# A five-layer leaky tanh recurrence: a reordered preparation, and x of two chunks turned by element-wise DMAs

## The chip, the cores and the metric

One core of one Trainium2 chip. TensorE multiplies, VectorE, ScalarE and GpSimd work element by element, SyncE and ScalarE issue the DMAs here. The metric is the device time of one execution in microseconds (us). The kernel before takes 862.85 us, the median of three runs (862.54 to 863.01).

## The reference

x has 2,048 rows of 256 numbers, in fp32. With five layers of width 256 and 30 steps:

```python
x_emb = x @ W_in.T + b_in
Wsc = Ws * scales[:, None, None]
h0 = zeros((5, 2048, 256))
def step(h):
    pre = concatenate([x_emb[None], h[:-1]], axis=0)
    tgt = tanh(einsum('lbi,loi->lbo', pre, Wsc) + bs[:, None, :])
    return 0.5 * h + 0.5 * tgt
y = h_final[-1] @ W_head.T + b_head      # after 30 steps, (2048, 128)
```

Layer 0 sees the same input in each step, so its target t0 is computed once.

## The kernel before

The rows of x are cut into four chunks of 512 (CH), and everything is kept transposed: 256 features are two blocks (HB) of 128 partitions, the 512 rows of a chunk lie along the free dimension. fp16 products with split operands keep fp32 accuracy: each operand has a high part (`t_hi`, `w_hi`) and a low part (`t_lo`, `w_lo`), and a product is high x high, high x low (both in `passes_hi`, L218 and L220) and low x high (`pass_lo`, L225). A product of one layer for one step is 12 matmuls of 128 x 128 x 512, accumulated in PSUM over the steps, so that h itself is never formed.

Because of the delay from layer to layer a chunk has 26 waves (25 for layers 1 and 2, whose last is made up from others). One loop over s runs through all waves of all chunks; in step s layer l works on its step s - (l - 1). The engines run this loop in parallel, each with a hand-written order, tied by semaphores: TensorE makes the products of layers 2 to 4; ScalarE makes the tanh of layers 1 to 4 (L543) and, from s = START_UP = 6 on, the high part of layer 1 (`high_part`, L561); VectorE makes the other high parts (L741), all low parts (L743), and layer 4's weighted sum (L769). Layer 1's own product, u, is the same in each step of a chunk: it is made once (`product_u`), used from PSUM twice and then kept in SBUF (`keep_u`).

For a new chunk, x is loaded as rows (`load_x`, SyncE, one buffer x_rows), turned by eight TensorE transposes (`transpose_x`, L329), split by ScalarE (`x_high`, L476) and VectorE (`x_low`, L616), multiplied with the folded weights A = W0 W_in (`product_t0`), passed through tanh (`target0`, L481), split (`split_t0`, L622) and multiplied into u. For chunk 1 this happens at s = 1 to 3, for chunks 2 and 3 in the last six waves of the chunk before (AHEAD = 6).

The preparation, once: the weights of the layers are loaded as rows; for each layer VectorE takes each row's absolute maximum, bounds it (row_guard) and cuts out its exponent (row_up, row_pow) (`row_powers`, L603 to L612); GpSimd scales the rows by it (wn_rows, L276); TensorE transposes them (`transpose_matrix`, L303); ScalarE and VectorE split them (`weight_high`, L492; `weight_low`, L630). From row_pow come the factors that undo the scaling: u_back and u_back_ramp (VectorE, L689 to L692), col_back and seven tables back (GpSimd, L279 and L282). A = W0 W_in is two groups of four products (L368), with the transposes of the first chunk between them. A chain of tiny products, the columns (`shared_columns` on TensorE, `column_input` and `column_step` on VectorE, `tanh_columns` on ScalarE, four parts), carries what is the same for all rows of x, the response to the biases in the first steps. The sum of a layer's first wave with it is L737. Bank 7 of PSUM holds the columns until layer 4 needs it.

## Time and profile before

| | |
|---|---|
| runs | 862.54, 862.85, 863.01 us |
| profiled execution | 862.79 us, of which the span is 860.9 us |
| TensorE matmul | 842.6 us busy, 98% of the span |
| VectorE | 680.0 us, 79% |
| ScalarE | 718.8 us, 84% |
| GpSimd | 9.0 us, 1% |

In the span's 40 slices of 21.5 us TensorE is at 9 tenths or more in all but the first and the last; its mean granted clock over the span is 0.995 of full. The DMA engines work mostly in the first slice. Matmuls overlap, so 0.38 us of one matmul in a row of the trace is not its cost: in the stream they start about 0.22 us apart.

### The profile page before, as it was taken

Reading aid. Unit: us, or ns where it says so; the run is one execution under the profiler, and the core shown is the slowest. Engines: PE = TensorE matmul, PEld = TensorE weight load, DVE = VectorE, ACT = ScalarE, POOL = GpSimd, SP = SyncE. Lnnn points to the kernel's source line nnn. Section 1 sums busy time; section 2 is a strip of 40 time slices with the busy share of each in tenths; the row PEclk is TensorE's granted clock in tenths of the full one; section 3 lists DMA queues with packets and bytes.
Section 4 is the critical chain, followed back from the end, with each engine's and each line's share of the span. In section 5 each row is a group of like instructions: output and inputs, shape, how many; then the busy total and the mean of one; then the engine's idle time right before and its main releaser. Section 6 shows DMA issues by size and latency. Waiting matters only on the chain.

```text
span 860.9 us, 11037 instructions
## 1 busy us (share of the span) xinstructions
PE 842.6 (98%) x4033; PEld 394.2 (46%) x4033; DVE 680.0 (79%) x764; ACT 718.8 (84%) x991; POOL 9.0 (1%) x24
## 2 busy tenths in 40 slices
PE   7899999999999999999999999999999999999996
PEld 5444444444444444444444444444444444444443
DVE  5887787787898777777888878787788887778876
ACT  3668989898787988989788898989878898898984
POOL 3000000000000000000000000000000000000000
PEclk9999999999999999999999999999999999999998
DMA  4000000000000000000000000000000000000000
GB/s 131 26 0 1 1 1 1 0 1 1 1 1 13 0 1 1 1 1 24 1 1 1 13 2 0 1 1 2 1 0 1 1 13 1 1 1 0 1 1 12
DMA packets 6364, 5.61 MB, mean 7 GB/s; under 512 B 412, under 2 KB 6312, under 8 KB 6312
## 3 DMA queue, kind: packets, MB, share of 16 engines
q1 hardware_dynamic: 6144, 4.92, 1.8%
q8 instruction: 32, 0.52, 0.3%
q14 instruction: 20, 0.16, 0.1%
q10 hardware_dynamic: 168, 0.01, 0.0%
HBM read 3.88 MB, written 1.05 MB: 6 GB/s over the span
## 4 chain that ended last, share of the span: by engine, by line
PE 95%; DVE 3%; issue 1%; ACT 1%; DMA 0%; DVEq 0%; ACTq 0%
PE ps L218 31%; PE ps L220 31%; PE ps L225 31%; DVE t_lo L743 1%; DVE t_hi L741 1%; PE ps L431 1%; DMA w_rows<-in_L_rec_Ws_dram 0%; PE ps L368 0%; PE ps L329 0%; ACT tgt L543 0%; DVE tgt L737 0%; DVE xT_lo L616 0%; DVE g L780 0%; DVE g L769 0%; DVE row_max L603 0%
## 5 line engine op out<-in xcount | busy, mean ns | idle before, releaser
L543 ACT ACTIVATE tgt<-ps,bias,back 128x512 f32<-128x512 f32 x616 | 462.4, 776 | 103.1 <-PE ps L225 101.5
L743 DVE SCALAR_TENSOR_TENSOR t_lo<-tgt,t_hi 128x1024 f16<-128x1024 f32 x308 | 377.3, 1225 | 153.7 <-ACT t_hi L561 146.1
L218 PE MATMUL ps<-t_hi,w_hi 128*128 128x512 f16 x1248 | 473.8, 380 | 4.4 <-DVE t_hi L741 1.7
L220 PE MATMUL ps<-t_hi,w_lo 128*128 128x512 f16 x1248 | 473.7, 380 | 0.0
L225 PE MATMUL ps<-t_lo,w_hi 128*128 128x512 f16 x1248 | 370.9, 379 | 0.2 <-DVE t_lo L743 0.2
L218 PEld LDWEIGHTS ps<-t_hi,w_hi 128*128 128x128 f16 x1248 | 122.2, 98 | 151.7 <-issue 4.3
L225 PEld LDWEIGHTS ps<-t_lo,w_hi 128*128 128x128 f16 x1248 | 122.1, 98 | 148.4 <-DVE t_lo L743 1.2
L220 PEld LDWEIGHTS ps<-t_hi,w_lo 128*128 128x128 f16 x1248 | 122.3, 98 | 146.1 <-issue 0.6
L741 DVE TENSOR_SCALAR t_hi<-tgt 128x1024 f16<-128x1024 f32 x217 | 148.9, 686 | 2.9 <-ACT tgt L543 2.4
L543 ACT ACTIVATE tgt<-u_sb,bias 128x512 f32<-128x512 f32 x184 | 121.7, 710 | 0.0
L769 DVE SCALAR_TENSOR_TENSOR g<-tgt,g 128x1024 f32<-128x1024 f32 x99 | 120.6, 1218 | 1.0 <-ACT tgt L543 1.0
L561 ACT ACTIVATE t_hi<-tgt 128x1024 f16<-128x1024 f32 x91 | 95.3, 1047 | 0.1
L548 ACT ACTIVATE ps<-ps 128x1024 f32<-128x1024 f32 x36 | 36.3, 1008 | 1.1
L543 ACT ACTIVATE tgt<-ps,bias,u_back_ramp 128x512 f32<-128x512 f32 x16 | 11.6, 776 | 6.6 <-PE ps L225 6.6
L737 DVE TENSOR_SCALAR tgt<-tgt,h_col 128x512 f32<-128x512 f32 x24 | 11.0, 489 | 3.9 <-ACT tgt L543 3.6
L481 ACT ACTIVATE t<-ps,a_bias 128x512 f32<-128x512 f32 x8 | 5.1, 683 | 4.8 <-PE ps L225 4.8
L431 PE MATMUL ps<-head_lo,h_hi 128*128 128x128 f16 x32 | 6.1, 230 | 2.5 <-DVE h_lo L786 2.5
L519 ACT ACTIVATE t_col<-z_col 128x2 f32<-128x2 f32 (+1 forms) x4 | 0.8, 202 | 7.4 <-DVE z_col L639 7.4
L218 PE MATMUL ps<-xT_hi,a_hi 128*128 128x512 f32 x16 | 6.8, 426 | 0.0
L220 PE MATMUL ps<-xT_hi,a_lo 128*128 128x512 f32 x16 | 6.3, 392 | 0.0
L764 DVE TENSOR_SCALAR g<-tgt,h_col 128x512 f32<-128x512 f32 x8 | 3.5, 484 | 3.3 <-ACT tgt L543 2.9
L431 PE MATMUL ps<-head_hi,h_lo 128*128 128x128 f16 x32 | 6.2, 231 | 0.0
(85 smaller groups left out, 151.2 us busy)
## 6 DMA issues: line engine op xcount, KB each, us to landing
x_rows<-in_r_x_dram SPq DMA_DIRECT2D x4, 512.0 KB, 3.4
w_rows<-in_L_rec_Ws_dram SPq DMA_DIRECT2D x5, 256.0 KB, 5.5
out_dram<-y_sb SPq DMA_DIRECT2D x4, 256.0 KB, 2.2
w_in_rows<-in_L_rec_W_in_dram SPq DMA_DIRECT2D x1, 256.0 KB, 4.3
head_rows<-in_L_rec_W_head_dram SPq DMA_DIRECT2D x1, 128.0 KB, 5.5
b_head_all<-in_L_rec_b_head_dram SPq DMA_DIRECT2D x1, 64.0 KB, 5.1
w_scale<-in_L_rec_scales_dram ACTq DMA_DIRECT2D x1, 2.5 KB, 3.3
bias_rows<-in_L_rec_b_in_dram ACTq DMA_DIRECT2D x1, 1.0 KB
```

What stands on the lines that cost most here:

```text
L218: nc.tensor.matmul(out, weights_hi[:, k, cols], moving_hi[:, k, :], start=(start and k == 0), stop=False, skip_group_check=True)
L220: nc.tensor.matmul(out, weights_lo[:, k, cols], moving_hi[:, k, :], start=False, stop=False, skip_group_check=True)
L225: return nc.tensor.matmul(out, weights_hi[:, k, cols], moving_lo[:, k, :], start=False, stop=(k == HB - 1), skip_group_check=True)
L431: last = nc.tensor.matmul(ps[:, HEAD_BANK, n * OUT:(n + 1) * OUT], a, b, start=(k == 0 and n == 0 and j == 0), stop=(k == HB - 1 and j == ...
L481: nc.scalar.activation(t0[:, o, :], ps[:, (SETUP_BANK if c else FIRST_T0_BANK) + o, :], ACT.Tanh, bias=a_bias[:, o:o + 1]).then_inc(t0_tan ...
L543: nc.scalar.activation(tgt[l][:, parity, o, :], source, ACT.Tanh, bias=bias[:, 1 + l, o:o + 1], scale=scale).then_inc(tanh_done[l], 1)
L548: nc.scalar.mul(z, z, FOLD[w + 1]).then_inc(folded[l], 1)
L561: nc.scalar.mul(flat(t_hi[1][:, m % 2]), flat(tgt[1][:, m % 2]), T_UP[n % WAVES]).then_inc(hi_part[1], 1)
L737: last = nc.vector.tensor_scalar(t[:, o, :], t[:, o, :], h_col[:, l - 1, o:o + 1], None, ALU.add)
L741: nc.vector.tensor_scalar(t_hi[l][:, parity], t, T_UP[w], None, ALU.mult).then_inc(hi_part[l], 1)
L743: nc.vector.scalar_tensor_tensor(out=t_lo[l][:, parity], in0=t, scalar=T_UP[w], in1=t_hi[l][:, parity], op0=ALU.mult, op1=ALU.subtract).th ...
L769: nc.vector.scalar_tensor_tensor(out=g4[:], in0=t, scalar=SUM_UP[w], in1=g4[:], op0=ALU.mult, op1=ALU.add).then_inc(sum_done, 1)
```

## The change

The third and the fourth chunk of x are no longer loaded as rows. Each is fetched by two DMAs of ScalarE's queue, whose access pattern turns it: partition p of x_cols receives element p of each of 512 rows. All four are issued at s = 3. `x_high_of_columns` and `x_low_of_columns` read x_cols; the transposes of these two chunks on TensorE are gone, as are two loads on SyncE. The first and second chunk stay as they were.

The preparation is reordered:

- TensorE starts with seven products of the identity with itself. The transposes of matrix 1 stand inside the product of target 0, those of matrix 3 behind u's, those of matrix 4 behind the first product of layer 2.
- `row_powers` is taken apart. VectorE keeps the maxima, the first two guards and row_up; GpSimd makes the guards of layers 3 and 4, u_back and u_back_ramp, and makes col_back and the first factor table before it scales matrix 4, the six other tables behind that. The powers of layers 2 to 4 are one instruction. The first column operations are ahead of layer 1's maximum.
- The first wave of layer 1 is split by halves (`split_first`), and its product (`first_product`) takes it by halves.
- ScalarE makes the high part of layer 1 from the second wave on, not the seventh. It waits for two of the factor tables before the first tanh of layer 2, and for all one wave later.
- The input of the columns' second and fourth part is made earlier, x's low part for chunk 1 later; bank 7 is waited for only ahead of the half that uses it.

The diff, cut to its core and moved left:

```diff
-START_UP = 6
+HI_ON_DVE = 1
...
+x_cols = sb("x_cols", [P, 2, HB, CH])
...
+WARM_BANK, WARM_UPS = 1, 7
...
+def splits_until(l, m):
+    return m if l == 1 else m + 1
...
-        if c + 2 < NCH:
-            load_x(c + 2)
...
-    pool.wait_ge(scale_in, 16)
-    for l in range(1, L):
-        pool.wait_ge(row_pow_done[l], 2)
+    def scale_rows(l):
+        pool.wait_ge(row_up_done, l)
         pool.wait_ge(w_rows_in[l], 16)
         for o in range(HB):
...
+    def row_guards(l):
+        pool.wait_ge(row_max_done, l)
+        nc.gpsimd.tensor_scalar(row_guard[:, l, :], row_max[:, l, :], scale_down[:, l:l + 1], ROW_LEAST,
+                                ALU.mult, ALU.max).then_inc(row_guard_done[l], 1)
+    def layer_factors(p):
+        nc.gpsimd.tensor_scalar(flat(back[:, p - LEAST, 2:L, :]), flat(row_pow[:, 2:L, :].bitcast(f32)),
+                                HALF * 2.0 ** (-p - 1), None, ALU.mult).then_inc(back_done, 1)
+    pool.wait_ge(scale_in, 16)
+    pool.wait_ge(scale_down_done, 2)
+    scale_rows(1)
+    pool.wait_ge(row_pow_done, 1)
+    nc.gpsimd.tensor_scalar(u_back[:], row_pow[:, 1, :].bitcast(f32), HALF / T0_UP, None,
+                            ALU.mult).then_inc(u_back_done, 1)
+    for w in range(FROM_PSUM):
...
+    scale_rows(2)
+    row_guards(3)
+    scale_rows(3)
+    row_guards(4)
+    pool.wait_ge(row_pow_done, 2)
     nc.gpsimd.tensor_scalar(flat(col_back[:, 2:L, :]), flat(row_pow[:, 2:L, :].bitcast(f32)),
                             HALF * HALF / G_UP, None, ALU.mult).then_inc(back_done, 1)
-    for p in range(LEAST, TOP + 1):
-        nc.gpsimd.tensor_scalar(flat(back[:, p - LEAST, 2:L, :]), flat(row_pow[:, 2:L, :].bitcast(f32)),
-                                HALF * 2.0 ** (-p - 1), None, ALU.mult).then_inc(back_done, 1)
+    layer_factors(LEAST)
+    scale_rows(4)
+    for p in range(LEAST + 1, TOP + 1):
+        layer_factors(p)
...
                 passes_hi(ps[:, bank + o, :], a_hi, a_lo, xT_hi, o, k, True)
+            if c == 0 and k == 0:
+                transpose_matrix(1)
...
     pe.wait_ge(ident_ready, 1)
+    for _ in range(WARM_UPS):
+        nc.tensor.matmul(ps[:, WARM_BANK, 0:P], ident[:], ident[:], start=True, stop=True)
...
-    transpose_matrix(1)
     product_t0(0)
     pe.wait_ge(a_bias_done, 1)
     transpose_matrix(2)
-    transpose_matrix(3)
     pe.wait_ge(w_lo_done[1], 1)
     product_u(0)
-    transpose_matrix(4)
+    transpose_matrix(3)
     shared_columns(0)
+    def first_product():
+        for k in range(HB):
+            pe.wait_ge(first_hi, k + 1)
+            for o in range(HB):
+                passes_hi(ps[:, Z_BANK[2] + o, :], w_hi[:, 2], w_lo[:, 2], t_hi[1][:, 0], o, k, True)
+        for o in range(HB):
+            for k in range(HB):
+                pe.wait_ge(first_lo, k + 1)
+                last = pass_lo(ps[:, Z_BANK[2] + o, :], w_hi[:, 2], t_lo[1][:, 0], o, k)
+            last.then_inc(mm_done[2], 1)
...
-        pe.wait_ge(hi_part[l - 1], m + 1)
+        pe.wait_ge(hi_part[l - 1], splits_until(l - 1, m))
...
-        if n == 0 and l == LAST:
-            pe.wait_ge(col_y, len(COLUMNS))
...
         for o in range(HB):
+            if n == 0 and Z_BANK[l] + o == COL_BANK:
+                pe.wait_ge(col_y, len(COLUMNS))
...
-            if 0 <= n < TOTAL and not (l == 2 and i == WAVES1):
+            if (s, l) == (0, 2):
+                first_product()
+                transpose_matrix(4)
+            elif 0 <= n < TOTAL and not (l == 2 and i == WAVES1):
                 layer(l, n)
...
-            if c > 0 and i == WAVES - AHEAD:
-                transpose_x(c + 1)
-            elif c > 0 and i == WAVES - AHEAD + 2:
+            if c > 0 and i == WAVES - AHEAD + 2:
                 product_t0(c + 1)
...
+    def load_columns(c):
+        for k in range(HB):
+            act.dma_start(x_cols[:, c - 2, k, :], x[c * CH:(c + 1) * CH, k * P:(k + 1) * P].rearrange("n p -> p n"),
+                          allow_slow_non_contiguous=True).then_inc(x_cols_in[c], 16)
...
+    def x_high_of_columns(c):
+        act.wait_ge(x_cols_in[c], 16 * HB)
+        act.wait_ge(t0_mm, HB * c)
+        nc.scalar.copy(flat(xT_hi[:]), flat(x_cols[:, c - 2])).then_inc(xT_hi_done, 1)
...
     target0(0)
     weight_high(2)
-    weight_high(3)
     act.wait_ge(u_back_done, 1 + FROM_PSUM)
...
             if s == 0 and l == 1:
+                weight_high(3)
+            elif s == 1 and l == 1:
+                high_part(1)
                 weight_high(4)
-                act.wait_ge(back_done, BACKS)
+                act.wait_ge(back_done, 2)
...
                 tanh_columns(1)
+                act.wait_ge(back_done, BACKS)
...
-            if l == 2 and s >= START_UP and 0 < i < WAVES1 and s < TOTAL:
+            if l == 2 and s > HI_ON_DVE and 0 < i < WAVES1 and s < TOTAL:
                 high_part(s)
...
             target0(1)
+            for later in range(2, NCH):
+                load_columns(later)
         if 0 < c and c + 1 < NCH:
             if i == WAVES - AHEAD + 1:
-                act.wait_ge(xT_mm, c + 2)
-                x_high()
+                x_high_of_columns(c + 1)
             elif i == WAVES - AHEAD + 3:
                 target0(c + 1)
...
-    def row_powers(l):
+    def row_maxima(l):
         dve.wait_ge(w_rows_in[l], 16)
         nc.vector.tensor_reduce(row_max[:, l, :], w_rows[:, l], axis=AXES.X, op=ALU.max,
...
+    def row_guards(l):
         dve.wait_ge(row_max_done, l)
         nc.vector.tensor_scalar(row_guard[:, l, :], row_max[:, l, :], scale_down[:, l:l + 1], ROW_LEAST,
-                                ALU.mult, ALU.max).then_inc(row_guard_done, 1)
-        dve.wait_ge(row_guard_done, l)
+                                ALU.mult, ALU.max).then_inc(row_guard_done[l], 1)
+    def row_ups(l):
+        dve.wait_ge(row_guard_done[l], 1)
         nc.vector.tensor_scalar(row_up[:, l, :], row_guard[:, l, :].bitcast(i32), EXPONENT, EXPONENT,
-                                ALU.bitwise_and, ALU.bitwise_xor).then_inc(row_pow_done[l], 1)
-        nc.vector.tensor_scalar(row_pow[:, l, :], row_guard[:, l, :].bitcast(i32), EXPONENT, None,
-                                ALU.bitwise_and).then_inc(row_pow_done[l], 1)
+                                ALU.bitwise_and, ALU.bitwise_xor).then_inc(row_up_done, 1)
+    def row_powers(first, end):
+        nc.vector.tensor_scalar(flat(row_pow[:, first:end + 1, :]), flat(row_guard[:, first:end + 1, :]).bitcast(i32),
+                                EXPONENT, None, ALU.bitwise_and).then_inc(row_pow_done, 1)
...
+    def x_low_of_columns(c):
+        dve.wait_ge(xT_hi_done, c + 1)
+        nc.vector.tensor_tensor(flat(xT_lo[:]), flat(x_cols[:, c - 2]), flat(xT_hi[:]).bitcast(f32),
...
-    row_powers(1)
+    dve.wait_ge(col_t, 1)
+    column_h(1)
+    column_halves(0, 1, LAST, 1)
+    row_maxima(1)
+    row_guards(1)
+    row_ups(1)
+    row_powers(1, 1)
     a_low(0)
-    row_powers(2)
+    row_maxima(2)
     a_low(1)
     x_low(0)
     dve.wait_ge(a_mm, HB + 1)
...
     nc.vector.tensor_tensor(a_bias[:], ps[:, BIAS_BANK, A_BIAS_AT:A_BIAS_AT + HB], bias[:, 1, :],
...
-    row_powers(3)
+    row_guards(2)
+    row_ups(2)
+    row_maxima(3)
     weight_low(1)
-    row_powers(4)
-    dve.wait_ge(row_pow_done[1], 2)
-    nc.vector.tensor_scalar(u_back[:], row_pow[:, 1, :].bitcast(f32), HALF / T0_UP, None,
-                            ALU.mult).then_inc(u_back_done, 1)
-    for w in range(FROM_PSUM):
-        nc.vector.tensor_scalar(u_back_ramp[:, w, :], row_pow[:, 1, :].bitcast(f32), RAMP[w] * HALF / T0_UP, None,
-                                ALU.mult).then_inc(u_back_done, 1)
-    dve.wait_ge(col_t, 1)
-    column_h(1)
-    column_halves(0, 1, LAST, 1)
     split_t0(0)
+    row_ups(3)
     weight_low(2)
-    weight_low(3)
-    dve.wait_ge(back_done, 1)
+    row_maxima(4)
...
+    def split_first():
+        dve.wait_ge(h_col_ready, 1)
+        for o in range(HB):
+            t = tgt[1][:, 0, o, :]
+            dve.wait_ge(tanh_done[1], o + 1)
+            nc.vector.tensor_scalar(t, t, h_col[:, 0, o:o + 1], None, ALU.add).then_inc(first_add, 1)
+            dve.wait_ge(first_add, o + 1)
+            nc.vector.tensor_scalar(t_hi[1][:, 0, o, :], t, T_UP[0], None, ALU.mult).then_inc(first_hi, 1)
+        for o in range(HB):
+            dve.wait_ge(first_hi, o + 1)
+            nc.vector.scalar_tensor_tensor(out=t_lo[1][:, 0, o, :], in0=tgt[1][:, 0, o, :], scalar=T_UP[0],
+                                           in1=t_hi[1][:, 0, o, :], op0=ALU.mult,
+                                           op1=ALU.subtract).then_inc(first_lo, 1)
...
-            if s == 1 and l == 1:
-                weight_low(4)
+            if (s, l) == (0, 1):
+                split_first()
+                row_ups(4)
+                row_powers(2, 4)
+                weight_low(3)
+                dve.wait_ge(back_done, 1)
                 column_input(0)
+                continue
             if (s, l) == (1, 2):
                 column_step(0)
-            elif (s, l) == (2, 2):
+            elif (s, l) == (2, 3):
                 x_low(1)
-                column_input(1)
-                column_step(1)
-            elif (s, l) == (2, 3):
                 column_input(2)
                 column_step(2)
             elif (s, l) == (3, 4):
-                column_input(3)
                 column_step(3)
             if l < LAST:
-                split(l, n, l > 1 or n % WAVES == 0 or n < START_UP)
+                split(l, n, l > 1 or n % WAVES == 0)
             elif n < TOTAL - 1:
                 add_target(n)
             if l == 2 and n % WAVES == WAVES1 - 1:
                 last_sum(c)
+            if (s, l) == (1, 1):
+                weight_low(4)
+            elif (s, l) == (1, 2):
+                column_input(1)
+                column_step(1)
+            elif (s, l) == (2, 3):
+                column_input(3)
         if s == 0:
             dve.wait_ge(b_head_in, 16)
-        if s == START_UP:
+        if s == HEADT_AT - 2:
             scale_head()
         if s == HEADT_AT + 1:
             head_low()
...
             split_t0(1)
```

## Rows read from the trace of the kernel before

**Rows 1.** The page, first part: busy time, share of the span, instructions.
```profile
span 860.9 us, 11037 instructions
PE 842.6 (98%) x4033; PEld 394.2 (46%) x4033; DVE 680.0 (79%) x764; ACT 718.8 (84%) x991; POOL 9.0 (1%) x24
```

**Rows 2.** Windows: stretch, length, busy time and count by engine, granted clock, DMA share, GB/s.
```profile
30.00:40.00 10.00, 8.31 (x56) 4.00 (x55) 8.38 (x20) 5.84 (x11) 0.00 (x0) 0.83 0.17 53
50.00:850.00 800.00, 800.00 (x3770) 368.03 (x3769) 638.60 (x673) 693.48 (x950) 0.53 (x1) 1.00 0.01 2
```

**Rows 3.** Waits of TensorE: for whom, us in total, times, longest.
```profile
PE ps L218 <- DVE t_hi L741: 1.7, 1, 1.7
PE ps L320 <- DVE g_lo L649: 1.7, 1, 1.7
```

**Rows 4.** Timeline of TensorE in the stream: start, duration, line, operands, count.
```profile
393.85 1.04 PE L329 MATMUL ps<-ident,x_rows 128*128 128x128 f32 x8
394.72 0.38 PE L218 MATMUL ps<-t_hi,w_hi 128*128 128x512 f16 x1
...
600.87 1.04 PE L329 MATMUL ps<-ident,x_rows 128*128 128x128 f32 x8
```

**Rows 5.** Timeline of TensorE in the opening.
```profile
4.83 1.09 PE L303 MATMUL ps<-ident,w_rows 128*128 128x128 f32 x4 [4.83 <-DMA w_rows<-in_L_rec_Ws_dram]
...
8.62 1.91 PE L329 MATMUL ps<-ident,x_rows 128*128 128x128 f32 x8
10.33 1.92 PE L368 MATMUL ps<-w_full,w_in_rows 128*128 128x256 f32 x4
...
12.99 0.63 PE L303 MATMUL ps<-ident,wn_rows 128*128 128x128 f32 x4
```

**Rows 6.** Timeline of all engines, 15.5 to 21 us (in brackets: idle before, releaser).
```profile
15.54 1.09 POOL L276 TENSOR_SCALAR wn_rows<-w_rows,w_scale,row_up 128x256 f32<-128x256 f32 x2 [3.52 <-DVE row_pow L611]
16.04 1.27 ACT L481 ACTIVATE t<-ps,a_bias 128x512 f32<-128x512 f32 x2 [1.79 <-PE ps L225]
17.76 0.75 DVE L622 TENSOR_SCALAR t_hi<-t 128x512 f16<-128x512 f32 x2
18.32 0.38 PE L218 MATMUL ps<-t_hi,w_hi 128*128 128x512 f16 x1 [0.97 <-DVE t_hi L622]
19.99 1.89 POOL L282 TENSOR_SCALAR back<-row_pow 128x6 f32<-128x6 f32 x7
20.74 1.45 ACT L543 ACTIVATE tgt<-ps,bias,u_back_ramp 128x512 f32<-128x512 f32 x2 [2.47 <-PE ps L225]
```

**Rows 7.** Timeline of all engines, 21 to 48 us.
```profile
21.65 1.06 DVE L737 TENSOR_SCALAR tgt<-tgt,h_col 128x512 f32<-128x512 f32 x2 [0.54 <-ACT tgt L543]
23.47 1.23 DVE L743 SCALAR_TENSOR_TENSOR t_lo<-tgt,t_hi 128x1024 f16<-128x1024 f32 x1
...
30.92 1.01 ACT L476 CAST xT_hi<-ps 128x1024 fp32r<-128x1024 f32 x1 [0.84 <-PE ps L329]
...
34.42 2.77 ACT L543 ACTIVATE tgt<-ps,bias,back 128x512 f32<-128x512 f32 x4
...
47.60 0.38 PE L218 MATMUL ps<-t_hi,w_hi 128*128 128x512 f16 x1 [1.67 <-DVE y_col L636]
```

**Rows 8.** DMA issues; then packets of windows 2.3:2.6, 859:861, 394:402 (count, MB, engine share).
```profile
0.73 0.43 ACTq L469 DMA_DIRECT2D w_scale<-in_L_rec_scales_dram  x1
2.26 2.27 SPq L237 DMA_DIRECT2D w_rows<-in_L_rec_Ws_dram  x4
L242 SPq DMA_DIRECT2D x_rows<-in_r_x_dram x4: 368/379/462, 1.8 to 394.9; - x4
...
q10 hardware_dynamic: 25, 0.00, 3.8%
...
q1 hardware_dynamic: 528, 0.26, 43.5%
...
q1 hardware_dynamic: 528, 0.52, 19.3%
```

More of the change, by code:

```diff
@@ L27, in leaky_tanh_stack @@
     AHEAD = 6
-    START_UP = 6
+    HI_ON_DVE = 1
     HEAD_AT = LAST - 1
-    HEADT_AT = START_UP + 2
+    HEADT_AT = 8
     assert IN == H and OUT == P and LAST == 4
@@ L153, in leaky_tanh_stack @@
         x_in = sem("x_in")
+        x_cols_in = [sem(f"x_cols_in{c}") for c in range(NCH)]
         y_stored = sem("y_stored")
@@ L158, in leaky_tanh_stack @@
         row_max_done = sem("row_max_done")
-        row_guard_done = sem("row_guard_done")
-        row_pow_done = [sem(f"row_pow_done{l}") for l in range(L)]
+        row_guard_done = [sem(f"row_guard_done{l}") for l in range(L)]
+        row_up_done = sem("row_up_done")
+        row_pow_done = sem("row_pow_done")
         wn_done = [sem(f"wn_done{l}") for l in range(L)]
@@ L204, in leaky_tanh_stack @@
         first_done = sem("first_done")
+        first_add = sem("first_add")
+        first_hi = sem("first_hi")
+        first_lo = sem("first_lo")
         split_done = [None] + [sem(f"split_done{l}") for l in range(1, LAST)]
@@ L278, in _ @@
                                             ).then_inc(wn_done[l], 1)
+            def row_guards(l):
[12 more added lines that the diff above has]
+            for w in range(FROM_PSUM):
+                nc.gpsimd.tensor_scalar(u_back_ramp[:, w, :], row_pow[:, 1, :].bitcast(f32), RAMP[w] * HALF / T0_UP, None,
+                                        ALU.mult).then_inc(u_back_done, 1)
+            scale_rows(2)
[3 more added lines that the diff above has]
+            pool.wait_ge(row_pow_done, 2)
             nc.gpsimd.tensor_scalar(flat(col_back[:, 2:L, :]), flat(row_pow[:, 2:L, :].bitcast(f32)),
                                     HALF * HALF / G_UP, None, ALU.mult).then_inc(back_done, 1)
-            for p in range(LEAST, TOP + 1):
-                nc.gpsimd.tensor_scalar(flat(back[:, p - LEAST, 2:L, :]), flat(row_pow[:, 2:L, :].bitcast(f32)),
-                                        HALF * 2.0 ** (-p - 1), None, ALU.mult).then_inc(back_done, 1)
+            layer_factors(LEAST)
+            scale_rows(4)
+            for p in range(LEAST + 1, TOP + 1):
+                layer_factors(p)
             nc.gpsimd.memset(ones[:], 1.0).then_inc(head_diag_done, 1)
@@ L417, in layer @@
                     if o == 0:
-                        pe.wait_ge(split_done[l - 1], m + 1)
+                        pe.wait_ge(split_done[l - 1], splits_until(l - 1, m))
                     for k in range(HB):
@@ L534, in layer @@
                         act.wait_ge(mm_done[l], HB * n + o + 1)
-                    if o == 0 and m >= 2:
-                        act.wait_ge(sum_done if l == LAST else split_done[l], m - 1)
+                    if o == 0 and l == 1 and m == 2:
+                        act.wait_ge(first_lo, HB)
+                    elif o == 0 and m >= 2:
+                        act.wait_ge(sum_done if l == LAST else split_done[l], m - 1 if l == LAST else splits_until(l, m - 2))
                     if l == 1:
@@ L616, in x_low @@
                 nc.vector.tensor_tensor(xT_lo[:], ps[:, SETUP_BANK:SETUP_BANK + HB, :], xT_hi[:].bitcast(f32),
+                                        ALU.subtract).then_inc(xT_done, 1)
+            def x_low_of_columns(c):
+                dve.wait_ge(xT_hi_done, c + 1)
+                nc.vector.tensor_tensor(flat(xT_lo[:]), flat(x_cols[:, c - 2]), flat(xT_hi[:]).bitcast(f32),
                                         ALU.subtract).then_inc(xT_done, 1)
@@ L738, in split @@
                     last.then_inc(first_done, 1)
-                    dve.wait_ge(first_done, (n // WAVES) * (LAST - 1) + l)
+                    dve.wait_ge(first_done, (n // WAVES) * (LAST - 1) + l - 1)
                 if high_here:
                     nc.vector.tensor_scalar(t_hi[l][:, parity], t, T_UP[w], None, ALU.mult).then_inc(hi_part[l], 1)
-                dve.wait_ge(hi_part[l], m + 1)
+                dve.wait_ge(hi_part[l], splits_until(l, m))
                 nc.vector.scalar_tensor_tensor(out=t_lo[l][:, parity], in0=t, scalar=T_UP[w], in1=t_hi[l][:, parity],
@@ L839, in _ @@
                     if i == WAVES - AHEAD + 1:
-                        x_low(c + 1)
+                        x_low_of_columns(c + 1)
                     elif i == WAVES - AHEAD + 3:
```

## The prediction

> **What bounds the kernel now.** The page comes first: TensorE is busy for 842.6 us, and the span is 860.9 [rows 1]. The windows say where it is not: from 50 to 850 us its busy time equals the window, at the full clock, beside 693.48 us of ScalarE and 638.60 of VectorE; from 30 to 40 us it is busy for 8.31 of 10 and its granted clock averages 0.83 [rows 2]. TensorE's waits and the rows of its timeline name the holes of the preparation: 4.83 us for the first matrix [rows 5], 0.97 for the halves of target 0 [rows 6], 1.7 for the first half of layer 1 and 1.7 for the column halves [rows 3], 1.67 for the column input ahead of 47.60 [rows 7]. So the kernel is a preparation of 47.60 us, in which dependences set the pace, and then an unbroken TensorE stream. Two kinds of edit can shorten it: work taken out of the stream, and an earlier start of the stream. Nothing else counts, unless ScalarE, which is idle for 13% of the stream, is stopped.
>
> The profiled execution took 862.79 us, 1.9 more than its span; the median of the runs shown is 862.85. I subtract from 862.79.
>
> **Part 1, transposes out of the stream.** For the third chunk eight transposes start at 393.85 and the next product at 394.72: 0.87 us [rows 4]. The fourth chunk has eight more, from 600.87, so **1.74 us** leave a stream that is full on both sides. ScalarE's copy and VectorE's subtraction stay in their places and read SBUF instead of PSUM. No row shows the copy from SBUF; I take the 1.01 us of now [rows 7], and even half of it more or less would be covered by ScalarE's idle share. This part holds only if the four new DMAs neither stop ScalarE nor land late (part 4).
>
> **Part 2, up to the first tanh of layer 1, which starts at 20.74** [rows 6]. (a) Order. The tanh of target 0 starts at 16.04 and takes some 0.64 for each half, but VectorE starts to split it only at 17.76 [rows 6], because the fourth row maximum, its powers, three back factors and four column operations lie ahead. Those now go to GpSimd, or ahead of layer 1's maximum (where VectorE waits for a load), or behind the split. Then the first half is split at 16.7 to 17.1. TensorE had been idle for 0.97 before its product at 18.32, so it was ready at 17.35, with the transposes of matrices 2 and 3 done [rows 6]; matrix 3's no longer stand there (0.5), and it starts near 17.25. Gain **1.05 us**. The new waits: GpSimd scales matrix 2 only once its row factor is ready, near 14.75; two halves take 1.09 [rows 6], so TensorE has them at 15.85 and asks at 16.2, when target 0's product ends. Matrix 3 follows on GpSimd, behind the guards, near 17.3 and before TensorE asks for it.
> (b) Clock. The windows print a granted clock of 1.00 for the opening, but the same eight transposes take 1.91 us at 8.62 and 1.04 in the stream, and four take 1.09 at 4.83 and 0.63 at 12.99 [rows 4, 5]: before 12.99 TensorE is at its lower level, 1.2 GHz, above all in this stretch. Seven products on the identity now run from about 1.5 us, when it is ready; the first matrix comes at 4.83, so they delay nothing unless they take over 3.3 us. If the full level then comes earlier, what can shrink is 0.46 of the first transposes, half of each group of four products (1.92 at 10.33, as much at 6.75) and 0.87 of the x transposes: 3.1 us at most, zero at least. I take 0.87 and the second group's 0.86, less 0.2 for VectorE's low parts, which then come last: **1.5 us**. It is the middle of the two ends: what TensorE did before the level rose was work since 4.83, and now it works 3.3 us sooner.
>
> **Part 3, from that tanh (call its start U) to the unbroken stream.** Before, the stream begins at 47.60 = U + 26.86, with layer 4's first product, five layers (2.6 us each at full clock) after U. I lay out the new order with the durations of rows 6 and 7, in us behind U.
> The first product of layer 2: tanh 0.8, add 0.5, high half 0.4, so 1.75 instead of 2.75; its low halves are ready at 4.0, it ends at 4.85. VectorE makes the row powers at 4.3; behind them GpSimd makes two tables (0.27 to 0.4 each), then scales matrix 4 (1.09), so the transposes of matrix 4, which TensorE has queued ahead of the next layer, wait until 6.1: layer 2's second wave could have begun at 5.9 and begins at 6.6.
> ScalarE: second wave's tanh to 3.4, its high part (1.05, new there) to 4.45, w_hi of matrix 4, layer 2's first tanh 5.0 to 6.4, column tanh, u kept to 7.9, layer 1's third tanh to 9.2, x's high part when x is turned, 10.9 to 11.9, then the second column tanh at once, since its input is now made before layer 2's split. That is the large item: before, the column tanh waited for VectorE, and layer 2's second tanh began at 34.42 = U + 13.7 [rows 7]; now it begins at 12.15. High part of wave 2 to 14.6, so layer 2's third product starts at 14.65; its low pass waits for VectorE (1.23 behind the high part) until 15.9. Layer 3's second product 17.65 to 20.3, the last columns 0.3, target 0's product for chunk 1 to 23.4; layer 4 follows without a hole, its input having been split at 22.9. The stream begins at U + 23.4, **3.5 us** earlier.
> Of these, 1.7 are the slow clock, 10 us at 0.83 [rows 2], which fell behind a hole of 1.7 [rows 3]. My layout has holes of 1.2 and 0.7 only and I leave the clock up; if it falls all the same, 1.7 come back. My positions are good to 0.3 us each, six of them in a row: 1.5 us either way.
>
> **Part 4, the four element-wise DMAs.** Neighbouring elements of a partition lie 1,024 bytes apart in DRAM, so I count one packet for each of 128 x 512 elements of 4 bytes: 65,536 a DMA, 4,096 for each of 16 engines. No row shows such a transfer. Bounds of a packet's price: 25 packets of the small constants took 3.8% of 16 engines' 0.3 us, 7.3 ns each, but came at 25 in 0.3 us, or 192 ns apart on an engine; 528 packets of a 256 KB store took 43.5% of 32 us, 26.4 ns each; 528 of a 512 KB load 19.3% of 128 us, 46.8 ns [rows 8]. From half to one KB the price rises by 20.4 ns, so a packet without bytes is left with some 6 ns: the small end is the nearer. Needed: the DMAs are issued behind target 0 of chunk 1, at U + 27.6, near 46 us; the copy for chunk 2 comes near 388 us, that for chunk 3 near 594 (rows 4, less the gains so far). That is 342 us for 8,192 packets an engine, and 548 for 16,384: all on time below 33.4 ns. At 7.3 they take 120 us, at 26.4 433; I take them as on time, at no price. At 192 ns they would take 3,146 us.
> Issue: DMAs of 128 and 512 rows hold their queue for 0.43 and 0.37 to 0.46 us [rows 8]; four of 0.43 are 1.7 us of ScalarE, once. Behind them stand the next wave's tanh of layer 1 and its high part, for which TensorE waits; in my layout that part is still ready 0.7 us before TensorE wants it, so nothing; 1 us if that cover is gone. SP loses two loads, and only stores follow on it.
>
> Sum: 862.79 - 1.74 - 1.05 - 1.5 - 3.5 = **855.0 us**.
>
> **The rivals.** (A), the other side: ScalarE is held while an element-wise DMA's packets are made. For it: they are 128 times as many as an x load's, and ScalarE's queue is in order, so TensorE starves for the tanh behind. Against it: 512 rows hold a queue no longer than 128, and four loads were issued in 2.27 us while earlier ones had yet to land [rows 8]. It decides from a hold of some 2 us. If three DMAs must drain before the fourth is taken, 12,288 packets an engine cost 90 us at 7.3 ns and 324 at 26.4: 945 to 1,179 us. The Trainium skill, page "Perfetto Trace Analysis", section "DMA Instruction — HWDGE (DVE, Sync)", has the sequencer busy until all descriptors of a DMA are generated; by that rule this rival would be the forecast, and the rows of 128 and 512 do not bear it out.
> (B) The queue is free but the data are late: above 33.4 ns a packet. At 46.8 ns chunk 3 lands at 46 + 767 = 813 us, 219 late: 1,074 us. The 512 KB row speaks for it, its bytes against it. The Trainium skill, page "DMA: Bandwidth & Descriptors", section "Rules for kernel authors", has one descriptor for each element of a strided last dimension, and a 19-fold penalty against the hardware transpose; with its 261 GB/s for that, an estimate for the 1 MiB is 76 us, which would be on time.
> (C) The opening's clock stays as it is, and it falls again, or two or three waits appear, in the loop's head: 1.5 and up to 2.5 are lost, 859.0 us.
> (D) The full clock comes at once, and the layout's holes close: 862.79 - 1.74 - 1.05 - 3.1 - 4.4 = 852.5 us.
> (E) The new order gives nothing, as GpSimd's chain up to matrix 4 replaces what VectorE no longer holds up: 861.0 us, by part 1 alone.
>
> **How the numbers follow.** Forecast, 853.5 to 857: 0.42. D: 0.13. C: 0.20. E: 0.06. A: 0.11. B: 0.08. The likeliest gives 855.0. The range runs from 851.5 to 861.5; it leaves out A and B, 0.19, and takes in the bounds of the clock, the layout and matrix 4. About 0.2% is what a measurement of this kernel can tell from no change; half of E lies within it. Faster 0.78, same 0.03, slower 0.19.
>
> **What would show it.** Part 1: no transposes near 390 and 597 us, and no wait of ScalarE for a DMA ahead of its two copies. Part 2: the x transposes near 1.04 us at the opening; t's split at most 0.1 behind its tanh; layer 1's first tanh near 18.2. Part 3: layer 4's first product near 41.6, granted clock 1.00 from 20 to 50. Part 4: four entries of ScalarE's queue of about 0.4 us near 46, landings before 388 and 594. Wrong would be entries of tens of microseconds there (A), a copy that waits for a DMA (B), TensorE waiting for matrix 4's rows (E), or a clock below 1.00 behind a hole (C).

## The result, and the profile after

| | time, us (median; lowest to highest) | ratio to the kernel before, 95% interval |
|---|---|---|
| before | 862.93 (862.54 to 863.50) | |
| after | 972.82 (971.18 to 974.06) | 1.127 (1.1256 to 1.1284) |

The change makes the kernel 12.7% slower. The profiled execution took 972.03 us, with a span of 970.2. The prediction, 855.0 with a range up to 861.5, was wrong; what happened is its rival A. First the page's parts 1 and 2, busy time and the slices (here of 24.3 us), with two queues of part 3 and the chain of part 4:

```profile
span 970.2 us, 11043 instructions
PE 844.0 (87%) x4031; PEld 392.9 (40%) x4031; DVE 675.8 (70%) x754; ACT 722.2 (74%) x996; POOL 9.7 (1%) x29
...
PE   7920001999999999999999999999999999999997
...
ACT  4600002898989788989898888989897889898984
...
PEclk9975555999999999999999999999999999999999
DMA  3099999950000000000000000000000000000000
...
q10 hardware_dynamic: 262376, 1.06, 28.3%
q1 hardware_dynamic: 5088, 3.87, 1.3%
...
PE 84%; ACTq 8%; issue 5%; ACT 1%; DVE 1%; DMA 0%; POOL 0%; DVEq 0%; POOLq 0%
```

TensorE is busy for 844.0 us, against 842.6 before [rows 1]: no work was added, the time is idle time. It lies in slices 3 to 7, in which ScalarE is idle too and the DMA engines, empty before, are busy. ACTq, ScalarE's queue of DMAs, holds 8% of the chain. The waits of ScalarE and TensorE (line waited for: us in total, times, longest) and then the rows of ScalarE's timeline around 47 us and of TensorE's at 167 (start, duration, operation, in brackets the idle time ahead of it) name the place:

```profile
ACT tgt L601 <- issue: 114.1, 1, 114.1
```

```profile
PE ps L225 <- ACT t_hi L619: 112.3, 2, 111.9
```

```profile
47.06 0.73 ACTq L524 DMA_DIRECT2D x_cols<-in_r_x_dram  x1
...
47.83 37.75 ACTq L524 DMA_DIRECT2D x_cols<-in_r_x_dram  x1
```

```profile
47.83 114.84 ACTq L524 DMA_DIRECT2D x_cols<-in_r_x_dram  x3
163.06 1.33 ACT L601 ACTIVATE tgt<-u_sb,bias 128x512 f32<-128x512 f32 x2 [114.07 <-issue]
```

```profile
166.72 0.61 PE L225 MATMUL ps<-t_hi,w_hi 128*128 128x512 f16 x1 [111.94 <-ACT t_hi L619]
```

The first DMA leaves ScalarE's sequencer after 0.73 us. The second is held for 37.75, and the three held ones together for 114.84 (the later row groups them). The next tanh of layer 1 starts at 163.06, and TensorE waits 111.94 us for the high part that ScalarE makes from it. The trace's row for the line of the DMAs gives shortest, median and longest entry in ns, the first and last start, and the time from issue to landing:

```profile
L524 ACTq DMA_DIRECT2D x_cols<-in_r_x_dram x4: 731/38132/38518, 47.1 to 124.2; - x4
...
DMA to landing us min/median/max: 41.3/79.4/79.9
```

The first DMA lands 41.3 us after its issue; the fourth, issued at 124.2, 79.9 after it, near 204 us. Both chunks are in SBUF long before 388 and 594 us. A held entry of 38.13 us for 4,096 packets on each engine makes 9.3 ns a packet.

The windows show the rest of the kernel (us, busy time and instructions of TensorE, its weight loads, VectorE, ScalarE and GpSimd, then the granted clock, the DMA share and GB/s):

```profile
47.00:165.00 118.00, 7.78 (x37) 3.33 (x34) 4.82 (x11) 3.88 (x7) 0.00 (x0) 0.56 1.75 7
165.00:850.00 685.00, 683.28 (x3206) 313.43 (x3207) 548.80 (x580) 595.82 (x818) 0.53 (x1) 0.99 0.11 2
```

Behind the hold the stream is as dense as before [rows 2]: TensorE works 683.28 of 685 us, while the last packets land.

### The profile page after: what moved, and what is told of

The parts are those of the page before. It is cut to its first block, busy times and chain, and to the rows that moved or that the text cites. A ratio compares the mean times of both kernels' runs of the same rounds, so it can differ in the third digit from the quotient of the medians.

```text
span 970.2 us, 11043 instructions
## 1 busy us (share of the span) xinstructions
PE 844.0 (87%) x4031; PEld 392.9 (40%) x4031; DVE 675.8 (70%) x754; ACT 722.2 (74%) x996; POOL 9.7 (1%) x29
## 3 DMA queue, kind: packets, MB, share of 16 engines
q10 hardware_dynamic: 262376, 1.06, 28.3%
HBM read 3.88 MB, written 1.05 MB: 5 GB/s over the span
## 4 chain that ended last, share of the span: by engine, by line
PE 84%; ACTq 8%; issue 5%; ACT 1%; DVE 1%; DMA 0%; POOL 0%; DVEq 0%; POOLq 0%
PE ps L225 28%; PE ps L227 28%; PE ps L232 28%; ACTq L524 8%; ACT tgt L601 1%; PE ps L477 1%; DMA w_rows<-in_L_rec_Ws_dram 0%; POOL wn_rows L284 0%; PE ps L405 0%; ACT t_hi L619 0%; ACT t L538 0%; PE ps L336 0%; PE ps L362 0%; DVE g L866 0%; DVE g L855 0%
## 5 line engine op out<-in xcount | busy, mean ns | idle before, releaser
L827 DVE TENSOR_SCALAR t_hi<-tgt 128x1024 f16<-128x1024 f32 x211 | 144.8, 686 | 2.0 <-ACT tgt L601 1.7
L619 ACT ACTIVATE t_hi<-tgt 128x1024 f16<-128x1024 f32 x96 | 100.6, 1047 | 0.1
L601 ACT ACTIVATE tgt<-z_again,bias,back 128x512 f32<-128x512 f32 x8 | 6.0, 806 | 0.0
L549 ACT CAST w_hi<-ps 128x512 f16<-128x512 f32 x4 | 2.3, 585 | 4.9 <-PE ps L336 4.9
L872 DVE SCALAR_TENSOR_TENSOR h_lo<-g,h_hi 128x512 f16<-128x512 f32 x8 | 5.5, 692 | 0.3
```

Of the source, the lines that this page charges most:

```text
L601: nc.scalar.activation(tgt[l][:, parity, o, :], source, ACT.Tanh, bias=bias[:, 1 + l, o:o + 1], scale=scale).then_inc(tanh_done[l], 1)
L619: nc.scalar.mul(flat(t_hi[1][:, m % 2]), flat(tgt[1][:, m % 2]), T_UP[n % WAVES]).then_inc(hi_part[1], 1)
L827: nc.vector.tensor_scalar(t_hi[l][:, parity], t, T_UP[w], None, ALU.mult).then_inc(hi_part[l], 1)
```

## The experiments

Two theories stood after the result. **Held entry**: an element-wise DMA isn't taken while an earlier one of its queue is unfinished, and the engine that issues it stands still. **Traffic**: 65,536 packets of 4 bytes slow everything that shares the DMA engines or SBUF, whoever issues them. The other question was what the two parts of the change are worth without the hold. The name in brackets is the run's. "Kernel 5" below is the kernel of experiment 5, and so on; the expectations' "run with SyncE" is kernel 1, their "run with the early row powers" kernel 9.

**1. The four DMAs on SyncE (e1).** The kernel after, with

```diff
+                    sp.dma_start(x_cols[:, c - 2, k, :], x[c * CH:(c + 1) * CH, k * P:(k + 1) * P].rearrange("n p -> p n"),
...
             load_x(1)
+            sp.wait_ge(t0_mm, 2 * HB)
+            for later in range(2, NCH):
+                load_columns(later)
...
-                    act.dma_start(x_cols[:, c - 2, k, :], x[c * CH:(c + 1) * CH, k * P:(k + 1) * P].rearrange("n p -> p n"),
...
-                    for later in range(2, NCH):
-                        load_columns(later)
```

> The changed kernel with its four element-wise DMAs issued by SyncE, at the same point in time (behind the product of target 0 for chunk 1). Theory (ScalarE's instruction queue is held, the packets themselves are harmless): SyncE is held for some 114 us instead and nobody waits for it; the time is 862.9 less 3.35 (first product of layer 4 at 44.25 instead of 47.60) less 1.74 (sixteen transposes): 857.8 us, and no hole of TensorE after 45 us. Rival (262,144 small packets slow the core wherever they are issued, or the copy from SBUF is the slow one): over 862 us, with matmuls more than 0.216 us apart or ScalarE waiting between 50 and 200 us.

857.24 us (856.66 to 858.99), ratio 0.9932 (0.9919 to 0.9944). The hold is still there, on SyncE, where nobody stands behind it:

```profile
L257 SPq DMA_DIRECT2D x_cols<-in_r_x_dram x4: 731/39106/39402, 44.7 to 124.0; - x4
```

```profile
50.00:60.00 10.00, 10.00 (x48) 4.57 (x47) 8.73 (x13) 9.69 (x14) 0.00 (x0) 1.00 1.87 7
```

With the DMA engines as busy as in the hold of after (the last two columns; a share above 1 means that the packets' times overlap on an engine) TensorE works through all of 50 to 60 us at the full clock, and for 115.00 of the 115 us from 50 to 165. So the traffic costs TensorE nothing, and the cost of after is the place of the issue: 972.82 - 857.24 = 115.6 us, against 0.73 + 114.84 = 115.6 for the four entries.

**2. The preparation alone (e2)**, x by rows and transposes as before.

> The changed kernel with x of chunks 2 and 3 loaded as rows and turned on TensorE, as before: the rebuilt preparation alone. Theory: 862.9 - 3.35 = 859.5 us. Rival (the preparation's gain is lost later, since ScalarE now makes the high part of layer 1 in the early waves): 861 to 863 us, with waits of TensorE between 45 and 60 us.

859.52 us (858.53 to 861.40), ratio 0.9961 (0.9948 to 0.9975).

**3. The DMAs alone, on SyncE (e3)**, in the kernel before.

> The kernel before with x of chunks 2 and 3 fetched by the four element-wise DMAs, issued by SyncE: the second half of the change alone, without the hold. Theory: 862.9 - 1.74 = 861.1 us. Rival (packets disturb, or the copy from SBUF is slower): 862.5 us or more.

861.52 us (860.44 to 863.42), ratio 0.9971 (0.9959 to 0.9982): 2.2 less than the runs of before beside it (863.74). From kernel 2 to kernel 1 the same edit gives 859.52 - 857.24 = 2.3.

**4. The DMAs alone, on ScalarE (e5)**, back to back at s = 3, in the kernel before.

> The kernel before, its preparation untouched, with the four element-wise DMAs issued back to back by ScalarE at s = 3, as in the change. Theory (the whole loss is the hold of ScalarE's queue): queue entries of 0.7, then three of about 38 us, and 863.7 + 115 - 1.7 = 977 us. Rival (the loss needs the rebuilt preparation, in which ScalarE has more to do): under 900 us.

973.71 us, ratio 1.1273 (1.1245 to 1.1302), 3.3 less than the 977 expected. The slowdown is there without any of the new preparation.

**5. One by one (e6).** The kernel after, its DMAs on ScalarE, but eight waves apart:

```diff
-                if s == 3:
...
-                    for later in range(2, NCH):
-                        load_columns(later)
+                if s in (3, 11, 19, 27):
+                    load_columns(2 + (s - 3) // 16, (s - 3) // 8 % HB)
```

> The changed kernel with ScalarE issuing the same four DMAs one at a time, at s = 3, 11, 19 and 27, some 62 us apart. Theory (a DMA holds the queue only while an earlier one is unfinished): four entries of 0.73 us, no hole of TensorE, 857 to 859 us. Rival (each element-wise DMA holds its queue while its own packets are made, the first only escaping because nobody was measured behind it): three or four entries of tens of microseconds and over 900 us.

857.14 us (856.94 to 859.09), ratio 0.9929 (0.9910 to 0.9947). No entry is held:

```profile
L523 ACTq DMA_DIRECT2D x_cols<-in_r_x_dram x4: 636/636/735, 49.2 to 236.1; - x4
...
DMA to landing us min/median/max: 41.0/41.3/41.6
```

An element-wise DMA leaves the sequencer after 0.64 us although its packets need 41 to land. It is the one behind an unfinished one that waits.

The same run shows another queue beside such a DMA. ScalarE's fourth, issued at 236.1, lands some 41 us later. Within that time SyncE issues its first store of y (the row, and then the time to landing of all four stores):

```profile
272.66 0.40 SPq L257 DMA_DIRECT2D out_dram<-y_sb  x1
```

```profile
DMA to landing us min/median/max: 2.2/2.2/5.8
```

SyncE's queue takes the store in 0.40 us, as it takes every store, but this one lands after 5.8 us, where the others need 2.2. So the packets do slow another DMA, though not TensorE.

**6. Two pairs (e7)**, at s = 3 and s = 17.

> The changed kernel with the DMAs issued in two pairs, at s = 3 and s = 17. Theory (what can be taken is one element-wise DMA beyond which the next is held until the first has drained): entries of 0.7 and 38 us in each pair, two holes of about 38 us: 857.5 + 76 = 933 us. Rival (the store for packets takes a fixed number of microseconds of work across DMAs, so that a pair fits and only the third and fourth are held): 858 to 862 us.

933.16 us, ratio 1.0804 (1.0777 to 1.0831), 76.0 over kernel 5: two holds, one in each pair.

```profile
L523 ACTq DMA_DIRECT2D x_cols<-in_r_x_dram x4: 636/19240/37897, 49.3 to 196.3; - x4
```

```profile
PE ps L225 <- ACT t_hi L618: 69.4, 3, 34.7
```

**7. Eight DMAs of half the size (e11)**, back to back on ScalarE. Is it a number of packets that a queue can take (four whole ones in a row hold three), or an unfinished predecessor?

```diff
                 for k in range(HB):
+                    for r in range(0, CH, CH // 2):
...
-                act.wait_ge(x_cols_in[c], 16 * HB)
+                act.wait_ge(x_cols_in[c], 2 * 16 * HB)
```

> The changed kernel with each of the four DMAs cut into two of 256 rows (2,048 packets an engine), all eight issued back to back by ScalarE at s = 3. Theory (one element-wise DMA may be unfinished, whatever its size, and the next is held until it has drained): two entries... the first free, then seven of about 19 us, 133 us in all, some 990 us. Rival (a store of a fixed number of packets, at least the 4,096 of the first DMA, takes what fits): the first two free, six of about 19 us, 114 us in all, about 972 us as the change itself.

990.91 us, ratio 1.1463 (1.1432 to 1.1494). ScalarE's queue in the timeline and, for the line, its entries and landings:

```profile
47.28 18.80 ACTq L525 DMA_DIRECT2D x_cols<-in_r_x_dram  x2
66.11 115.84 ACTq L525 DMA_DIRECT2D x_cols<-in_r_x_dram  x6
```

```profile
L525 ACTq DMA_DIRECT2D x_cols<-in_r_x_dram x8: 393/19234/19239, 47.3 to 162.7; - x8
...
DMA to landing us min/median/max: 21.6/41.3/41.7
```

The first is free again after 0.39 us; the second is held for 18.4 and the six others for some 19.3 each, and all eight entries are 18.80 + 115.84 = 134.6 together. The second half would have fitted if a queue took the packets of one whole DMA. It was held all the same: an unfinished element-wise DMA of either size holds the next. A queue that stores fewer than the 2,048 packets an engine of one half would look the same here. It would also account for the loads at the start, which are taken one behind another while the x load with its 33 packets an engine (528 over 16) is unfinished [rows 8]. No run tells these two mechanisms apart.

**8. No products on the identity (e8)** (`WARM_UPS = 0`, the rest as kernel 1).

> As the run with SyncE, without the seven products of the identity. Theory (they bring TensorE's full clock earlier; 0.87 of the x transposes and about 0.8 of each of the two product groups depend on it): the transposes of x take 1.9 us again and the time is 1.5 to 2.5 us over that run, 858.8 to 859.8. Rival (the opening's path runs through loads and VectorE, so the clock is covered): within 0.5 us of that run's 857.2.

858.95 us (858.68 to 860.13), ratio 0.9944 (0.9929 to 0.9959), 1.8 over kernel 5, which has them, on the same chip; the intervals of the two ratios overlap. In its profile the opening runs as in the kernel before, 0.41 us later [rows 5]; but in kernel 5's own profile, with the products, the x transposes are as slow (kernel 8, then kernel 5):

```profile
9.03 1.91 PE L370 MATMUL ps<-ident,x_rows 128*128 128x128 f32 x8
```

```profile
8.83 1.91 PE L362 MATMUL ps<-ident,x_rows 128*128 128x128 f32 x8
```

So the products bring the full level earlier in some executions and not in others (part 2, next section).

**9. The row powers earlier (e4, e10).** Kernel 1 loses the gain of part 3 behind layer 1's first tanh (next section), where its profile has a hole of 1.98 us before matrix 4's transposes, and the granted clock falls:

```profile
24.17 0.66 PE L344 MATMUL ps<-ident,wn_rows 128*128 128x128 f32 x4 [1.98 <-POOL wn_rows L292]
```

```profile
25.00:30.00 5.00, 3.72 (x10) 1.44 (x11) 3.63 (x9) 4.39 (x8) 0.84 (x5) 0.67 0.00 0
```

GpSimd waits there for VectorE's row powers. Kernel 1 with these two lines moved from behind `split_first()` to between its high and low halves:

```diff
                     nc.vector.tensor_scalar(t_hi[1][:, 0, o, :], t, T_UP[0], None, ALU.mult).then_inc(first_hi, 1)
+                row_ups(4)
+                row_powers(2, 4)
...
                         split_first()
-                        row_ups(4)
-                        row_powers(2, 4)
```

> As the run with SyncE, and VectorE makes row_up of layer 4 and the row powers ahead of the two low halves of layer 1's first wave, so that GpSimd can scale matrix 4 sooner. Theory (the second half of the preparation is set by GpSimd's scaling of matrix 4, its transposes, and ScalarE's copy of them ahead of layer 2's tanh): these start 1.1 us sooner, TensorE's two holes of 1.98 and 1.45 shrink, and its clock may stay up from 26 to 29 us (1.7 us more): 855.0 to 856.8 us. Rival (another wait takes its place, the low halves, now 0.3 us later): 857.5 us or more.

853.78 us (853.67 to 857.20), ratio 0.9897 (0.9881 to 0.9912), 1.2 below the expected range; the same kernel again, in another comparison:

> The kernel with the early row powers once more, beside the run above. Theory: 8 to 10 us under the kernel before, as the first time.

854.58 us (853.48 to 857.28), ratio 0.9892 (0.9873 to 0.9912). The hole ahead of the transposes is 0.35 us, and the clock stays up, although TensorE is busy for no more of the window (rows of the first run; in it the transposes and the hole behind them lie where they lie in kernel 1):

```profile
24.16 0.66 PE L344 MATMUL ps<-ident,wn_rows 128*128 128x128 f32 x4 [0.35 <-POOL wn_rows L292]
```

```profile
25.00:30.00 5.00, 3.73 (x41) 2.34 (x42) 3.81 (x10) 4.39 (x8) 1.52 (x7) 1.00 0.00 0
```

**10. Layer 2's tanh ahead of w_hi of matrix 4 (e9).** ScalarE's copy of matrix 4 waits for those transposes, with layer 2's first tanh queued behind it. Kernel 9, with the copy behind `tanh_columns(0)` and VectorE's `weight_low(4)` behind `column_step(0)`:

```diff
                         high_part(1)
-                        weight_high(4)
                         act.wait_ge(back_done, 2)
...
                         tanh_columns(0)
+                        weight_high(4)
```

> As the run with the early row powers, and ScalarE copies matrix 4 behind the first tanh of layer 2 and the column tanh instead of ahead of them (VectorE's low part of matrix 4 follows the first column step). Theory (the 1.45 us that TensorE waits for that tanh is due to the copy, which waits for the transposes of matrix 4): that hole closes, about 1.2 us less than the run it is built on. Rival (layer 2's tanh doesn't set the start of the stream, as the chain through x's high part and the column tanh comes later anyway): within 0.4 us of it.

852.80 us (851.96 to 854.94), ratio 0.9869 (0.9851 to 0.9888), against 854.58 for kernel 9 on the same chip. The intervals overlap here too, but the profiles show where 1.6 of the 1.8 us are: the stream starts 22.35 us behind layer 1's first tanh, not 23.92 (table in the next section). The wait of TensorE for that tanh, 1.4 us in the kernels above, is gone:

```profile
25.00:30.00 5.00, 5.00 (x65) 3.32 (x64) 3.08 (x8) 4.07 (x7) 0.16 (x2) 1.00 0.00 0
```

This is the fastest of all, 1.3% faster than before and 12% faster than after.

## Why the prediction was wrong, step by step

| term | predicted, us | measured, us |
|---|---|---|
| part 1, transposes | 1.74 | 1.75 in the profiles; 2.2 and 2.3 in the medians, about 1 each way |
| part 2, U (layer 1's first tanh) starts at | 18.2 | 17.20 (before 20.74) |
| of this, order | 1.05 | 0.4 (20.74 to 20.35 in kernel 8; 0.8 but for a first matrix 0.41 later) |
| of this, clock | 1.5, at most 3.1 | 1.0 to 3.6 in the profiles (20.35 in kernel 8, 16.71 to 19.39 in nine with the products); 1.8 in the medians |
| part 3, stream begins at | U + 23.4 | U + 27.05 (before U + 26.86) |
| part 4, issue | 1.7, covered | 115.6, not covered |
| sum without the hold | 855.0 | 857.24 |

**Part 4 failed, and with it the forecast.** The step reads: "DMAs of 128 and 512 rows hold their queue for 0.43 and 0.37 to 0.46 us [rows 8]; four of 0.43 are 1.7 us of ScalarE, once". The price was taken from DMAs that differ from these in the one thing that counts. It holds for the first entry, 0.73 us, and by kernel 5 for each one that comes alone. Back to back the other three cost 114.84 us. The text had the mechanism, as rival A with three DMAs that must drain before the fourth is taken, and its 12,288 packets an engine at the measured 9.3 ns are 114 us. What was wrong was its chance, 0.11: the rows set against it were of DMAs of 128 and 512 rows, so they did not bear on it. The Trainium skill, page "Perfetto Trace Analysis", section "DMA Instruction — HWDGE (DVE, Sync)", has the issuing sequencer busy until all descriptors of a DMA are generated. The trace does not agree for the first entry, which is over in 0.73 us while its packets take 41. The other three are held for 38 us each, but while the packets of the DMA ahead of them drain: kernels 5 and 6 show that the same DMA is held or not by what is unfinished ahead of it.

What part 4 said of the data came true: nothing was late. The packets follow one another at 9.3 ns, between the ends of 7.3 and 26.4 and near the lower, as chosen. That was in part luck. The two ends are a packet's share of the engines' time, and by that measure a packet of x took 28.3% of 16 x 970.2 us over 262,376 packets, 16.7 ns, midway between them. That nearly two were under way on an engine at a time brought it to 9.3, and no term had that. The copy of ScalarE from SBUF takes as long as that from PSUM, as assumed, 1.04 us against 1.01 [rows 7] (kernel 1, both copies):

```profile
L536 ACT CAST xT_hi<-x_cols x2: 1035/1036/1036, 391.7 to 597.8; 128x1024 fp32r<-128x1024 f32 x2
```

**Part 1 was right** in its place and in its size. From layer 4's first product to the end of the span kernel 2 needs 856.7 - 43.49 = 813.21 us, kernel 1 855.4 - 44.55 = 810.85, which is 2.36 less. Up to the last twelve products of the head the difference is 851.24 - 43.49 - (850.55 - 44.55) = 1.75, the 1.74 of the forecast. The other 0.6 lies behind them (the first of the twelve, kernel 2 and kernel 1):

```profile
851.24 0.29 PE L479 MATMUL ps<-head_lo,h_hi 128*128 128x128 f16 x1 [0.95 <-DVE h_lo L870]
```

```profile
850.55 0.23 PE L485 MATMUL ps<-head_lo,h_hi 128*128 128x128 f16 x1 [0.95 <-DVE h_lo L873]
```

In kernel 2 the granted clock averages 0.57 over the 2 us from 850.7 and the rest of the twelve take 0.31 us each; in kernel 1 it is 1.00 from 849.4 to 851.4 and they take 0.22. Both end a span in which TensorE has waited for VectorE just before. Why the level falls a little earlier in one than in the other is not shown.

**Part 2: the clock term was near in the medians and far off in single executions, and more than half of the order's gain was lost again.** The opening of after, on TensorE, and layer 1's first tanh:

```profile
1.52 3.35 PE L396 MATMUL ps<-ident 128*128 128x128 f32 x14 [1.52 <-POOL ident L277]
5.33 0.71 PE L336 MATMUL ps<-ident,w_rows 128*128 128x128 f32 x4 [0.45 <-DMA w_rows<-in_L_rec_Ws_dram]
...
6.88 1.13 PE L405 MATMUL ps<-w_full,w_in_rows 128*128 128x256 f32 x4 [0.56 <-ACT w_full L557]
7.85 1.04 PE L362 MATMUL ps<-ident,x_rows 128*128 128x128 f32 x8
```

```profile
17.20 1.45 ACT L601 ACTIVATE tgt<-ps,bias,u_back_ramp 128x512 f32<-128x512 f32 x2 [1.97 <-PE ps L232]
```

The products on the identity hold nothing up: TensorE is idle for 0.45 us more until the matrix arrives. The first matrix, both groups of products (1.13 here, 1.92 before) and the x transposes (1.04, before 1.91) all run at 2.4 GHz [rows 5]. In this execution that is the upper end of the term, 3.1, not its middle. It is not so in each. Of the nine profiles of kernels with the products on the identity, six have the x transposes at 1.04 or 1.05 us and U between 16.71 and 17.42. In the three others (kernel 9's first run, kernels 5 and 6) the transposes took 1.66, 1.91 and 1.91 us and U was 18.90, 19.31 and 19.39. Kernel 8, without the products, has 20.35, in an execution that was the slowest of its six (860.13 us). So a difference between two profiles is no measure of the term; the medians give 1.8. What decides how early the level comes is not shown.

The order's 1.05 came out where it was placed: from target 0's tanh to U kernel 8 takes 20.35 - 16.64 = 3.71 us, the kernel before 20.74 - 16.04 = 4.70 [rows 6], 0.99 less. But in kernel 8 the first matrix came 0.41 us later, and target 0's tanh another 0.19, with matrix 1's transposes now standing in the product of target 0.

**Part 3 was mis-sized by the whole of its 3.5 us.** The start of the stream, which is layer 4's first product, against U, from the profiles:

| kernel | U | stream begins | behind U | from there to the span's end |
|---|---|---|---|---|
| before | 20.74 | 47.60 | 26.86 | 813.3 |
| after | 17.20 | 44.25 | 27.05 | with the hold |
| 1 | 17.42 | 44.55 | 27.13 | 810.85 |
| 9, first run | 18.90 | 42.84 | 23.94 | 810.86 |
| 9, second run | 17.14 | 41.06 | 23.92 | 810.84 |
| 10 | 17.10 | 39.45 | 22.35 | 810.85 |

The layout went wrong in one place, shown by these rows of after (GpSimd, TensorE, ScalarE and TensorE in turn):

```profile
21.77 2.13 POOL L284 TENSOR_SCALAR wn_rows<-w_rows,w_scale,row_up 128x256 f32<-128x256 f32 x2
...
23.95 0.66 PE L336 MATMUL ps<-ident,wn_rows 128*128 128x128 f32 x4 [1.98 <-POOL wn_rows L284]
...
24.64 0.59 ACT L549 CAST w_hi<-ps 128x512 f16<-128x512 f32 x1 [3.08 <-PE ps L336]
25.12 1.46 ACT L601 ACTIVATE tgt<-ps,bias,back 128x512 f32<-128x512 f32 x2
...
26.05 0.59 PE L225 MATMUL ps<-t_hi,w_hi 128*128 128x512 f16 x1 [1.45 <-ACT tgt L601]
```

It wrote "w_hi of matrix 4" between 4.45 and 5.0 behind U, although it had those transposes run only from 6.1. ScalarE's queue is in order, so the copy waits for them, at U + 7.4, and layer 2's first tanh starts at U + 7.9 instead of U + 5.0. The scaling of matrix 4 also took 2.13 us for its two halves where 1.09 had been taken [rows 6]. The two holes of TensorE, 1.98 and 1.45, are longer than the 1.2 and 0.7 of the layout, and behind them the granted clock is 0.50, the level of 1.2 GHz, from 26 to 29 us, as the text feared for 1.7 us of its sum. Kernel 9 takes the first hole away, keeps the clock, and starts the stream at U + 23.9, half a microsecond from the forecast's U + 23.4; kernel 10 takes the second away too. So the new order can give what the forecast had, but not with GpSimd's late start on matrix 4.

The sum without the hold missed by 2.2 us because errors went against each other: in kernel 1's profile 27.13 - 23.4 = 3.7 less than forecast from part 3, 18.2 - 17.42 = 0.8 more from part 2, 2.36 - 1.74 = 0.6 more from the clock at the head's end, for which there was no term, and 855.0 + 3.7 - 0.8 - 0.6 = 857.3. That the remainder came so near was luck.

## What to carry to other kernels

Put an element-wise DMA on the queue of an engine on which nobody waits, or issue the next one only when the last has landed; the same four DMAs cost 115 us or nothing by that alone. Take the price of an instruction from a row that is like it in what could cost (here the number of packets, and what is still in flight on its queue), and where no row is like it, give the rival its chance from the consequence and not from rows of another kind. When a step is moved, write behind it everything on every in-order engine that consumes its result, and what is queued behind that consumer.

## What was not expected of the hardware

- A queue takes a single DMA of 65,536 packets in 0.64 to 0.73 us, 41 us before it lands, and holds the next one until the first has all but drained, on ScalarE (38.1 us) as on SyncE (39.1 us), and for half the packets half as long (19.2 us).
- The packets of these DMAs took nothing from TensorE: 10.00 of 10 us busy, with 1.87 in the DMA column of the same row. A store issued beside them by another engine was taken in 0.40 us and landed after 5.8 instead of 2.2.
- Over 25 to 30 us TensorE's busy time was 3.72 us at a granted clock of 0.67 and 3.73 us at 1.00; the first had a hole of 1.98 ahead of it, the second of 0.35. Before, 8.31 of 10 us at 0.83 followed a hole of 1.7 [rows 2, 3].
- In the opening the full level comes at different times, with the same products ahead of it: eight x transposes took 1.04 to 1.91 us in nine profiles. So it does in executions of one kernel: U was 18.90 and 17.14 in two profiles of kernel 9, whose spans, 853.7 and 851.9, differ by just that.

Not tried, and open: whether DMAs of as many but larger packets hold their queue in the same way, at what number of packets between 33 and 2,048 an engine the hold begins, whether a row DMA behind an element-wise one is held too, and whether two element-wise DMAs on two engines' queues hold each other.
